# Routed experts' weights: which bf16 copies are made and when, with the setup inputs loaded first and the gate as the stationary operand

## What was changed

Experts 1 to 4 are cast to bf16 copies for all 8 slots, beside the chunks (32 casts as before, of other data). The 24 casts of experts 5 to 7 are issued one a tile, at the end of tiles 0 to 23. Expert 0 is gathered from fp32. From tile 1 on every slot is gathered from the copies; for tiles 5 to 26, whose expert may not be copied yet, a second gather from fp32 follows, whose indices are out of bounds where the copy is there, and which waits for the first to land. The small inputs of the setup go on ScalarE's DMA queue, and GpSimd waits for all small inputs before its first cast. The gate product has the gate's 8 columns stationary and is transposed back; the bias of W_out moves from two-row matmuls to a VectorE addition in the experts' stage; the buffers of x1 and of the recurrent output are three instead of two.

```diff
-CAST_J = (1, 3, 5, 7)
-CASTS_IT = len(CAST_J)
+
+CASTS_A = 32
+CASTS_IT = 4
 RB = 5
+YR = 3
 OOB = float(1 << 20)
 
+
+def copied(t):
+
+    n = CASTS_A + max(0, t - 3)
+    return min(NEXP, 1 + n // NJ) if t else 0
+
+
+def weights_due(t):
+
+    return sum(16 * (by_copy(i) + by_cast(i)) for i in range(t + 1))
 
...
+    k.bo_in = ext("bo", [128, D])
-    k.wbf = {j: scr(f"wbf{j}", [NEXP * 128, WCOL], BF16) for j in CAST_J}
+    k.wbf = [scr(f"wbf{j}", [(NEXP - 1) * 128, WCOL], BF16) for j in range(NJ)]
...
@@ -275,8 +293,6 @@
     s = nc.sync
     for n, _, _ in SMALL:
         s.dma_start(k.sm[n][:, :], k.small_in[n][:, :]).then_inc(k.small_ld, 16)
-    for n, _, _ in SETUP:
-        s.dma_start(k.su[n], k.small_in[n][:, :]).then_inc(k.small_ld, 16)
     for g in range(XR):
...
+    wait_chunks(s, k)
+    s.dma_start(k.bo[:, :], k.bo_in[:, :]).then_inc(k.bo_ld, 16)
+
+    for i in range(YR):
+        s.wait_ge(k.o_st[i], 16 * len(range(i, NT, YR)))
...
-def pool_cast(nc, k, e, j):
-
-    rows = slice(e * 128, (e + 1) * 128)
-    nc.gpsimd.dma_start(k.wbf[j][rows, :].rearrange("p (a b) -> p a b", b=2048),
-                        k.wt[j][rows, :].rearrange("p (a b) -> p a b", b=2048)).then_inc(k.cast_st, 16)
+def pool_cast(nc, k, n):
+
+    e, j = 1 + n // NJ, n % NJ
+    nc.gpsimd.dma_start(k.wbf[j][(e - 1) * 128:e * 128, :].rearrange("p (a b) -> p a b", b=2048),
+                        k.wt[j][e * 128:(e + 1) * 128, :].rearrange("p (a b) -> p a b", b=2048)).then_inc(k.cast_st, 16)
...
 def pool_program(nc, k):
     g = nc.gpsimd
     k.last_xs, k.last_tok = g.to_reg(NEXP * T - 1), g.to_reg(T - 1)
-    k.last_w = g.to_reg(NEXP * 128 - 1)
+    k.last_w = [g.to_reg((e + 1) * 128 - 1) for e in range(NEXP)]
+
+    g.wait_ge(k.small_ld, 16 * N_SMALL)
     for n in L1W:
         for hh in range(2):
             g.dma_start(k.w[n][:, hh * 4096:(hh + 1) * 4096].rearrange("p (a b) -> p a b", b=2048),
                         k.l1w_in[n][:, hh * 4096:(hh + 1) * 4096].rearrange("p (a b) -> p a b", b=2048)
                         ).then_inc(k.w_ld[n], 16)
-    for j in CAST_J:
-        pool_cast(nc, k, 0, j)
+    cast = 0
+    for _ in range(CASTS_IT):
+        pool_cast(nc, k, cast)
+        cast += 1
     for it in range(NCH):
         g.wait_ge(k.idx_rdy, it + 1)
         for sb in range(NSUB):
@@ -338,47 +360,53 @@
             g.wait_ge(k.ap1b, q + 1)
             g.indirect_dma_start(k.xsd[:, :], bass.IndirectOffsetOnAxis(k.idx[:, q:q + 1], 0),
                                  k.xn1b[sb][:, :].bitcast(U32), None).then_inc(k.xs_st[sb], 16)
-        if it + 1 < NEXP:
-            for i, j in enumerate(CAST_J):
-                if i == CASTS_IT // 2 and it:
-
-                    for st in k.s2_st:
-                        g.wait_ge(st, 16 * it)
-                pool_cast(nc, k, it + 1, j)
+        for i in range(CASTS_IT):
+            if i == CASTS_IT // 2 and it:
+
+                for st in k.s2_st:
+                    g.wait_ge(st, 16 * it)
+            if cast < CASTS_A:
+                pool_cast(nc, k, cast)
+                cast += 1
 
...
     g.wait_ge(k.tab, 1)
-    if CAST_J:
-        g.wait_ge(k.cast_st, 16 * NEXP * CASTS_IT)
     for i in range(XR):
         g.wait_ge(k.x1_st[i], 16 * len(range(i, NG, XR)))
-    pool_weights(nc, k, 0, 0)
-    pool_weights(nc, k, 0, 1)
+    pool_fp32(nc, k, 0, 0)
+    pool_fp32(nc, k, 0, 1)
...
     k.banks.wait_full(g, ("wo", NG - 1, 1))
-    pool_weights(nc, k, 0, 7)
+    pool_fp32(nc, k, 0, 7)
     wait_chunks(g, k)
-    g.wait_ge(k.m_zero, 6)
+    g.wait_ge(k.m_zero, 2 + 2 * YR)
     pool_x1s2(nc, k, 0)
     for t in range(NT):
         for j in range(NJ):
             if t + 1 < NT:
                 g.wait_ge(k.mm2, 8 * t + j + 1)
                 pool_weights(nc, k, t + 1, j)
+                if j:
+                    pool_fp32(nc, k, t + 1, j - 1)
+                if j == NJ - 1:
+                    pool_fp32(nc, k, t + 1, j)
+            if j == 7 and cast < (NEXP - 1) * NJ:
+                pool_cast(nc, k, cast)
+                cast += 1
             if j == 1 and t + 2 < NT:
                 k.banks.wait_full(g, ("xt", t))
                 g.wait_ge(k.oi_rdy, t + 1)
...
+def by_copy(t):
+
+    return copied(t) > 0
+
+
+def by_cast(t):
+
+    return copied(t) <= min(t, NEXP - 1)
+
+
 def pool_weights(nc, k, t, j):
 
-    src = k.wbf[j] if j in CAST_J else k.wt[j]
-    pool_gather(nc, k, k.w_mld[j], k.wsl[j][:, :], src[:, :], k.widx[:, t:t + 1], k.last_w)
+    n = copied(t)
+    if by_copy(t):
+        nc.gpsimd.wait_ge(k.cast_st, 16 * NJ * (n - 1))
+        pool_gather(nc, k, k.w_mld[j], k.wsl[j][:, :], k.wbf[j][0:(n - 1) * 128, :], k.widx[:, t:t + 1], k.last_w[n - 2])
+
+
+def pool_fp32(nc, k, t, j):
+
+    if by_cast(t):
+        if by_copy(t):
+            nc.gpsimd.wait_ge(k.w_mld[j], weights_due(t) - 16)
+        pool_gather(nc, k, k.w_mld[j], k.wsl[j][:, :], k.wt[j][:, :], k.widf[:, t:t + 1], k.last_w[NEXP - 1])
 
 
 def pool_x1s2(nc, k, t):
 
-    g, i = nc.gpsimd, t % 2
+    g, i = nc.gpsimd, t % YR
     g.wait_ge(k.oi_rdy, t + 1)
-    if t >= 2:
-        g.wait_ge(k.o_st[i], 16 * (t // 2))
+    if t >= YR:
+        g.wait_ge(k.o_st[i], 16 * (t // YR))
     pool_gather(nc, k, k.x1g_ld[i], k.x1g[i][:, :], k.x1d[:, :], k.oi[:, t % 4:t % 4 + 1], k.last_tok)
     pool_gather(nc, k, k.s2g_ld[i], k.s2g[i][:, :], k.s2d[:, :], k.oi[:, t % 4:t % 4 + 1], k.last_tok)
...
@@ -495,9 +543,19 @@
     B.wait_empty(pe, ("tr1", g, 0))
     B.wait_empty(pe, ("tr1", g, 1))
     for ic in range(FC):
-        mm = pe.matmul(B.tile[b][:, sb * NEXP:(sb + 1) * NEXP], k.xTf[:, ic * 128:(ic + 1) * 128],
-                       k.sm["wgt"][:, ic * NEXP:(ic + 1) * NEXP], start=(ic == 0), stop=(ic == FC - 1))
+        mm = pe.matmul(B.tile[b][0:NEXP, sb * 128:(sb + 1) * 128], k.sm["wgt"][:, ic * NEXP:(ic + 1) * NEXP],
+                       k.xTf[:, ic * 128:(ic + 1) * 128], start=(ic == 0), stop=(ic == FC - 1))
     mm.then_inc(B.full[b] if sb == NSUB - 1 else k.lgs, 1)
+
+
+def pe_lt(nc, k, c):
+
+    pe, B = nc.tensor, k.banks
+    pb, full = B.open(pe, ("lt", c), 2)
+    for sb in range(NSUB):
+        tr = pe.transpose(pb[:, sb * NEXP:(sb + 1) * NEXP], k.lgT[:, sb * 128:(sb + 1) * 128],
+                          k.sm["idf"][0:NEXP, 0:NEXP])
+    tr.then_inc(full, 1)
 
 
 def pe_tr1(nc, k, g):
@@ -598,12 +656,11 @@
     pe, B = nc.tensor, k.banks
     sb = g % NSUB
     for n in range(2):
-        nsl = slice(n * 512, (n + 1) * 512)
         pb, full = B.open(pe, ("wo", g, n), n)
         for ic in range(FC):
-            pe.matmul(pb[:, :], k.h_bf[:, ic * TC + sb * 128:ic * TC + (sb + 1) * 128],
-                      k.w["W_out"][:, ic * D + n * 512:ic * D + (n + 1) * 512], start=(ic == 0), stop=False)
-        pe.matmul(pb[:, :], k.ones2[32:34, :], k.brow[32:34, nsl], start=False, stop=True).then_inc(full, 1)
+            mm = pe.matmul(pb[:, :], k.h_bf[:, ic * TC + sb * 128:ic * TC + (sb + 1) * 128],
+                      k.w["W_out"][:, ic * D + n * 512:ic * D + (n + 1) * 512], start=(ic == 0), stop=(ic == FC - 1))
+        mm.then_inc(full, 1)
 
 
 def pe_in(nc, k, d, oc):
@@ -680,16 +737,17 @@
     if front:
         pe_tr0(nc, k, 4 * f)
         pe_tr0(nc, k, 4 * f + 1)
+    if tail:
+        pe_lt(nc, k, c)
     if rec:
         pe_ga(nc, k, d, 2)
-    if tail:
-        pe_rank(nc, k, c)
-    if rec:
         pe_ga(nc, k, d, 3)
         pe_ga(nc, k, d, 4)
     if front:
         pe_tr0(nc, k, 4 * f + 2)
         pe_tr0(nc, k, 4 * f + 3)
+    if tail:
+        pe_rank(nc, k, c)
     if rec:
         pe_ga(nc, k, d, 5)
         pe_ga(nc, k, d, 6)
...
@@ -721,7 +779,7 @@
         if g < 8 * NT:
             if j == 0:
                 B.wait_empty(pe, ("xt", t))
-            pe.wait_ge(k.w_mld[j], 16 * (t + 1))
+            pe.wait_ge(k.w_mld[j], weights_due(t))
             pb, full = B.open(pe, ("m1", g), g % 2)
             for ic in range(FC):
                 mm = pe.matmul(pb[:, :], k.xgT[t % 2][:, ic * 128:(ic + 1) * 128],
...
@@ -768,6 +826,8 @@
 def act_setup(nc, k, st):
     a, P = nc.scalar, k.banks.tile
     su, cols = k.su, k.cols
+    for n, _, _ in SETUP:
+        a.dma_start(k.su[n], k.small_in[n][:, :]).then_inc(k.small_ld, 16)
     act_set(nc, SET_NLEXP)
     a.wait_ge(k.small_ld, 16 * N_SMALL)
     st.mark(a.activation(k.wTf[:, 0:FC], su["apT"], AF.Abs))
...
@@ -1299,14 +1359,22 @@
     return ap.rearrange("p (s o) -> p s o", o=1).to_broadcast([128, NSUB, NEXP])
 
 
+def dve_lgt(nc, k, c):
+
+    v = nc.vector
+    pb, free = k.banks.wait_full(v, ("lg", c))
+    v.wait_ge(k.x1_rdy, 8 * c + 8)
+    v.tensor_copy(k.lgT[:, :], pb[0:NEXP, :]).then_inc(free, 1)
+
+
 def dve_logits(nc, k, st, c):
 
     v, B = nc.vector, k.banks
     lg, lq, oh = sub_e(k.lg[:, :]), sub_e(k.lq[:, :]), sub_e(k.oh[:, :])
     rev = k.sm["rev8"][:, :]
-    pb, free = B.wait_full(v, ("lg", c))
+    pb, free = B.wait_full(v, ("lt", c))
```

(113 more changed lines are left out.)

## The program it belongs to

```python
x = L0_attn_x                                  # (8, 4096, 1024)
xn = _layernorm(x)
s = _L0_attn_ref(xn, ...)                      # q, k, v of 128 columns; M = d*M + k v^T; retrieved @ o_w.T * out_scale
g = _silu(_L0_ffn_ref(xn, ...))                # 64 columns, 16 inner, back to 1024
x = x + s * g
xn = _layernorm(x)
...
def _L1_attn_ref(x, W_in, b_in, W_gx, b_gx, W_ga, b_ga, a_param, W_out, b_out):
    x = x @ W_in + b_in
    gate_x = sigmoid(x @ W_gx + b_gx)
    gate_a = sigmoid(x @ W_ga + b_ga)
    log_a = -8.0 * gate_a * softplus(a_param)
    a, scale = exp(log_a), sqrt(1.0 - exp(2.0 * log_a))
    # over the 4096 tokens: h = a * h + scale * gate_x * x
    return h @ W_out + b_out
...
def _L1_ffn_ref(x, W1, W2, Wg, bg):            # 8 experts, W1 1024 x 4096, W2 4096 x 1024
    one_hot = one_hot(argmax(xf @ Wg + bg), 8)
    h = gelu(xf @ W1[e])
    y = h @ W2[e]
    out = the y of the token's own expert
...
x = x + _L1_attn_ref(xn, ...) * _silu(_L1_ffn_ref(xn, ...))
```

## The kernel as it stood

| | |
|---|---|
| time, median of 3 | 2672.24 us (2669.19 to 2692.75) |
| profiled execution | 2666.82 us, span 2665.8 us (core 5; cores 2631.5 to 2665.8) |
| TensorE matmul busy | 2032.2 us (76%), granted clock of core 5 0.913 |
| DVE, ACT, GpSimd busy | 920.0, 816.6, 538.7 us |
| GpSimd's DMA queue | 277.26 MB, 54.5% of 16 engines' span |
| other DMA queue | 52.41 MB, 5.7% |

### Profiler output for the unedited kernel

How to read it: one execution, slowest core, us unless ns; L and a number is a source line. 1 busy time by engine, 2 the same in 40 slices (tenths; PEclk the granted TensorE clock), 3 DMA queues, 4 the chain that set the end, 5 groups by cost and what they waited for, 6 DMA issues and landing times.

```text
span 2665.8 us, 32451 instructions; the slowest of 8 cores (2631.5 to 2665.8 us)
## 1 busy us (share of the span) xinstructions
PE 2032.2 (76%) x10416; PEld 975.3 (37%) x10416; DVE 920.0 (35%) x1873; ACT 816.6 (31%) x1217; POOL 538.7 (20%) x544
## 2 busy tenths in 40 slices
PE   0025788887878879678978959869599696886998
PEld 0012443443434344224433424334244342433444
DVE  0035566665666665442212212212122121121222
ACT  0013474656657466451111102111011110111111
POOL 0000000000000000102413324324134241322442
PEclk9997798898999889889989979989799898898999
DMA  9931699886888866482184582673924829366100
GB/s 146 108 92 41 95 149 153 141 162 116 148 118 146 125 113 127 112 185 83 58 188 132 131 201 68 130 186 79 233 78 101 222 78 220 107 156 177 49 24 1
DMA packets 89801, 331.74 MB, mean 124 GB/s; under 512 B 48582, under 2 KB 49350, under 8 KB 78376
## 3 DMA queue, kind: packets, MB, share of 16 engines
q0 software_dynamic: 71168, 277.26, 54.5%
q1 hardware_dynamic: 18472, 52.41, 5.7%
HBM read 1202.59 MB, written 129.63 MB: 500 GB/s over the span
## 4 chain that ended last, share of the span: by engine, by line
PE 57%; DMA 16%; DVE 8%; issue 7%; ACT 6%; SPq 5%; DVEq 0%; POOL 0%; ACTq 0%; POOLq 0%
PE ps L727 17%; PE ps L746 17%; PE ps L453 8%; DMA out<-x1g,oi 8%; DMA wsl<-wbf,widx 6%; PE ps L604 4%; SPq L277 3%; PE ps L735 2%; PE ps L498 2%; SPq L279 2%; DVE xi L1195 2%; DMA wsl<-wt,widx 1%; ACT aa L858 1%; DVE bst L1119 1%; ACT aa L856 1%
## 5 line engine op out<-in xcount | busy, mean ns | idle before, releaser
L727 PE MATMUL ps<-wsl,xgT 128*128 128x512 bf16 x2496 | 632.8, 400 | 228.6 <-DMA wsl<-wt,widx 185.6
L746 PE MATMUL ps<-wsl,hT 128*128 128x512 bf16 x2496 | 596.4, 382 | 0.0
L1031 ACT ACTIVATE hb<-ps 128x512 bf16<-128x512 f32 x312 | 186.3, 597 | 1225.5 <-PE ps L727 1225.5
L1569 DVE COPY hT<-ps 128x512 bf16<-128x512 bf16 x312 | 132.4, 424 | 1085.7 <-PE ps L735 1085.7
L727 PEld LDWEIGHTS ps<-wsl,xgT 128*128 128x128 bf16 x2496 | 248.2, 101 | 549.1 <-issue 292.6
L746 PEld LDWEIGHTS ps<-wsl,hT 128*128 128x128 bf16 x2496 | 233.9, 99 | 226.0 <-issue 8.7
L319 POOL DMA_INDIRECT wsl<-wbf,widx x156 | 168.1, 1077 | 337.8 <-PE ps L746 273.6
L319 POOL DMA_INDIRECT wsl<-wt,widx x156 | 155.1, 994 | 379.1 <-PE ps L746 295.0
L604 PE MATMUL ps<-w_W_out,xi_bf 128*128 128x512 bf16 x512 | 140.7, 424 | 63.7 <-DVE xi_bf L1211 63.7
L339 POOL DMA_INDIRECT xsd<-xn1b,idx x32 | 32.9, 1028 | 706.8 <-DVE idx L1337 700.4
L453 PE MATMUL ps<-xi_bf,w_W_ga 128*128 128x512 bf16 x512 | 131.9, 412 | 19.7 <-ACT aa L856 19.6
(11 more groups left out here) (195 smaller groups left out, 2186.8 us busy)
## 6 DMA issues: line engine op xcount, KB each, us to landing
wbf<-wt POOLq DMA_DIRECT2D x32, 2048.0 KB, 40.4
xr<-x SPq DMA_DIRECT2D x32, 512.0 KB, 7.9
x1d<-xr SPq DMA_DIRECT2D x32, 512.0 KB, 34.5
s2d<-cc SPq DMA_DIRECT2D x16, 512.0 KB, 7.9
s2d<-aa SPq DMA_DIRECT2D x16, 512.0 KB, 3.7
wsl<-wt,widx POOLq DMA_INDIRECT x156, 2.1
wsl<-wbf,widx POOLq DMA_INDIRECT x156, 2.9
w_W_in<-W_in POOLq DMA_DIRECT2D x2, 1024.0 KB, 14.6
```

The source lines that it names most:

```text
L727: mm = pe.matmul(pb[:, :], k.xgT[t % 2][:, ic * 128:(ic + 1) * 128], k.wsl[j][:, ic * 512:(ic + 1) * 512], start=(ic == 0), stop=(ic == FC ...
L746: mm = pe.matmul(B.tile[4 + 2 * (tq % 2) + n][:, :], k.hT[q % 2][:, hh * 128:(hh + 1) * 128], k.wsl[jq][:, 4096 + hh * D + n * 512:4096 + ...
L1031: a.activation(k.hb[g % 2][:, :], pb[:, :], AF.Gelu).then_inc(free, 1)
L1569: v.tensor_copy(k.hT[g % 2][:, :], pb.bitcast(BF16)[:, 0:512]).then_inc(free, 1)
```

## Expected

For tiles 5 to 26 GpSimd's round, near 41 us against TensorE's 30.5, was to set the pace. 2672 - 105 (start) - 14 (chunks) + 90 (experts' stage) = 2643 us, taken as 2630 for shorter casts, range 2510 to 2725.

## Measured

Run time went up by 5.5%.

The changed kernel takes 2836.5 us (median of 4, 2795.2 to 2918.7); the kernel before, run beside it, 2670.7 us. The ratio is 1.0552, with a 95% interval of 1.042 to 1.068. One of its four executions, 2918.7 us, ran with a granted clock of 0.77 on cores 4 to 7 against 0.88 to 0.89 on the others, and the ratio leaves such executions out on both sides. The profile shown is that of the slowest core, core 2, span 2835.0 us.

A forecast was written before the change was run, and what follows sets the result against it.

The forecast's parts named there:

- the counterweight: Experts' stage, tiles 5 to 26: GpSimd's cast, landing waits and 16 gathers outlast TensorE's tile; +155 us, stage about 90 us slower.
- The start: TensorE's first matmul: small inputs go first on two queues, 40 to 50 us instead of 154.2, about 105 us less.
- The chunks: In the chunks the bias matmuls go, an estimated 14 us; the gate's new form is worth little.
- The round of GpSimd: Tiles 5 to 26: near 41 us a plain round against TensorE's 30.5, 64 with a switch; +155 us.
- 22 us of slack: Experts' stage: subtracted from sixteen plain rounds of 41 us and five switch rounds of 64, giving 954 us.
- the two switches behind them: Experts' stage, the two later expert switches: they give back 63 us.
- The switches: Experts' stage: seven switches wait 31.6 us each for weights; eight bf16 slots land in 43 us, nearly fitting beside a tile.
- The gain that I saw in the switches: Experts' stage: bf16 weights and GpSimd's vanished 43 us behind a store would alone save most of 221 us.
- The rival outcomes: Tiles 5 to 26: casts of 18 us, rounds of 45, 2715 us (slower: 0.21); or landing waits hide, about 2420 us.
- The opposite outcome: Experts' stage: the landing waits hide, nearly all stalls go, about 2420 us; no chance of its own given.

## Review

### Why the prediction was wrong

I had forecast 2630 us, within 2510 to 2725; the measured time is 2836.5 us. The mechanism that I named as the counterweight was the right one, but it was sized too small: I put the experts' stage 90 us longer, and it became 185 us (core 5) to 280 us (core 2, the slowest) longer. Two smaller terms ahead of the stage failed as well.

**The main cause.** In tiles 5 to 26 the kernel runs at the pace of GpSimd's instruction stream, because three additions meet in it: a cast of 2 MB ahead of the gathers in the one DMA queue, a wait until a gather behind that cast has landed, and a second gather for every slot. Taken away one after the other they give: 2836.5 us with all three; 2649 us without the second gathers; 2565 us without the wait as well; 2429 us without the casts too (with experts 5 to 7 reading the copies of others). That is 188, 84 and 136 us in this order; in another order the shares would be other ones, since each hides partly behind the next. The third share holds the casts' place in the queue and their use of the DMA engines together. With the start alone changed the kernel before takes 2545 us, so the rest of the change, 2545 to 2429, was worth 116 us, and 408 us were paid for it.

**The start** (forecast: 105 us won). Right in kind: with the start alone changed the time falls by 118 us. The first matmul comes at 17 us where I had allowed 40 to 50.

**The chunks** (forecast: 14 us won). Nothing of it came. From the first matmul to the last product with W_out the changed kernel takes 1054.9 us in the mean over the cores, against 1046.6 with the start alone changed and 1041.9 before. Which part costs the 8 us is open.

**Between the chunks and the tiles** (forecast: nothing; the sum has no such term). I treated expert 0 from fp32 as free. From the last product of the chunks to the first of the experts it is 43 us instead of 10 to 11: the store that ends the chunks takes 33 us in the chain of core 2 instead of 5, while the DMA engines are 0.94 busy. With these two terms core 2 has won only 78 us at its first expert product instead of the 119 forecast, and the mean core 88.

**The round of GpSimd** (forecast: 155 us lost in it). This is the step that carries the miss. I put a plain round at 41 us, 14 for the cast and 27 for the gathers, and a round with a switch of expert at 64. The traces have 42.0 to 45.7 us for a plain round, as means of the eight cores, and 76 to 81 us for one with a switch. The switch is the larger miss: 15 us each on core 2, 76 us for the five, about as much as its plain rounds (15 beside casts at 4.7 us each, 71 us). The 14 us for the cast were nearly right, 14.5 to 16.8 us in the mean; on core 2 it is the rest of the plain round that is longer than I had it, 30.0 us instead of 27. I also counted 21 tiles where 22 have the second gathers, took off 22 us of slack that did not come, and set the two switches behind them to give back 63 us, where 42 came. In sum tiles 5 to 26 take 226 us more than before on core 5 and 315 us more on core 2, where I had 155. The slowest core sets the time, and I had calculated a mean one.

**The switches.** Two readings of the kernel before were off. First, I had priced a switch there at 31.6 us, from the sum of the waits on weights; the distance between tiles shows 40 us. Part of the difference is the clock: in a switch of the kernel before, the eight first products after a wait of 8 to 9 us take 3.4 to 3.6 us instead of 1.89. Second, I had split that wait into 12.5 us for an fp32 slot and 5.4 us for a bf16 slot, by which eight bf16 slots hide in 43 us. In an all-bf16 switch they arrive 5.8 to 8.0 us apart, 7.0 in the mean, and even without any cast beside the tiles a switch costs up to 17 us on core 5. The gain that I saw in the switches, most of 221 us, was in reach all the same: with the casts and the second gathers left out the experts' stage of core 5 is 159 us shorter than before (1281.4 against 1440.6 us). The fast bf16 slot of the mixed load had probably arrived in part under TensorE's wait for its slow neighbour; no run tests this.

**The rival outcomes.** I gave 2715 us to casts of 18 us and rounds of 45. Plain rounds of 45.5 to 45.7 us came on the two slowest cores, 2 and 3, with casts of 15.6 and 16.7 us in the mean; with the switches and the hand-over to the tiles it became 2836 us. The opposite outcome, 2420 us if the landing waits hide, was priced wrongly: with no landing wait and no second gather at all, but with the casts, the kernel takes 2565 us. The 2429 us come only with the casts gone as well, so that number is near by luck.

The Trainium skill's page "DMA: Bandwidth & Descriptors", section "SWDGE vs HWDGE vs iDMA", says that for DMAs issued by GpSimd only one queue or context is allocated. The trace is in keeping with it: an out-of-bounds gather behind a cast lands 13.5 to 21.8 us after the cast's issue in the plain rounds, while the gathers of the kernel before, most of them out of bounds, land 2.1 to 2.9 us after their issue in the median.

### What to carry to other kernels

Background transfers on the queue that also carries small, awaited transfers can cost their full length at each such wait, here 13.5 to 21.8 us for a gather that moves nothing. Before adding them, write down the round of the issuing engine (issue times, plus the transfer ahead of the first awaited landing) and compare it with the consumer's period. A fallback that is almost never needed still costs its issue: without casts beside the tiles, a round of 16 weight gathers and four other gathers and stores, 1.3 us each, with its landing waits took about 29 us on four cores and 31 to 33 us on the others, which leaves little or nothing under a tile of 30.5 us. And price a stall by the distance between repetitions rather than by a sum of attributed waits, on the slowest core: the sum leaves out what runs at half the clock after the wait. A transfer left out of the forecast because nobody waits for it can still delay one that somebody waits for, as the loads of expert 0 seem to have done to the last store.

### What the runs showed of the hardware

The same cast of 2 MB, beside the same kind of tile, held the next gather back for 13.5 us in one round and for 21.8 us in another, both on core 2; its three longest plain rounds of this kind, 19.5 to 21.8 us, are its first ones, and most later ones are at 13.5 to 14.5. The cores also differ as wholes: in the changed kernel cores 2 and 3 were the slowest (2835.0 and 2827.8 us against 2749.7 to 2780.1), without the casts beside the tiles it was cores 4 to 7 (2689.9 to 2734.1 us against 2605.6 to 2623.3 us). What decides either, the runs do not show.

The profile's line on HBM counts gathers in full even when their indices are out of bounds. Changed kernel, then one gather per slot:

```profile
DMA packets 117151, 382.62 MB, mean 135 GB/s; under 512 B 74292, under 2 KB 75060, under 8 KB 104184
...
HBM read 1731.47 MB, written 179.96 MB: 674 GB/s over the span
```

```profile
DMA packets 91805, 382.50 MB, mean 149 GB/s; under 512 B 48950, under 2 KB 49718, under 8 KB 78840
...
HBM read 993.27 MB, written 179.96 MB: 457 GB/s over the span
```

The 176 second gathers differ by 738 MB there, 4.2 MB each, which is their nominal size; the DMA line has the same bytes in both, and 144 more small packets for each gather. Such a gather moves no data but is not nothing: it takes 1.3 us of GpSimd and waits for what is ahead of it in the queue.
